# Four PSUM banks instead of two in the QKV projections, and six weight tiles per slot instead of seven in the attention

## What was changed

The QKV and V matmuls rotate over four PSUM banks, and a matmul waits for the copy-out four before it instead of two before it. Each slot in the attention emits six quantization units instead of seven. What is not emitted in a slot comes in later slots; whatever is left after the last chunk is emitted behind it.

```diff
@@ Q and K
-            b = idx % 2
-            if idx >= 2:
-                wait("tensor", "e_qkv", idx - 1)
+            b = idx % 4
+            if idx >= 4:
+                wait("tensor", "e_qkv", idx - 3)
@@ V
-            b = idx % 2
-            if idx >= 2:
-                wait("tensor", "e_v", idx - 1)
+            b = idx % 4
+            if idx >= 4:
+                wait("tensor", "e_v", idx - 3)
@@ in the attention, at the end of a head pair
             if _wsum_done[0] and p < 7:
-                drain_wq(7)
+                drain_wq(6)
             if qc >= 1 and p < 7:
                 drain_wt(4)
```

## The program it belongs to

```python
x = L0_attn_x                                   # (8, 2048, 1024)
qkv = grouped_linear(x, w_qkv, None)            # 8 groups of 128 -> 384
attn = softmax(q @ k.T)                         # 16 heads, q scaled by 1/8
x = _layernorm(x + grouped_linear(attn @ v, w_proj, b_proj))
# _bitlinear(x, w) = _act_quant(x) @ _weight_quant(w).T
gate = silu(_bitlinear(x, w_gate))              # 1024 -> 4096
up = _bitlinear(x, w_up)
x = _layernorm(x + _bitlinear(gate * up, w_down))
```

## Where the time went without the edit

| what | value |
|---|---|
| time, median of 2 runs | 2158.96 us (2158.04 to 2159.88) |
| the profiled execution's own time | 2152.57 us |
| its span on the slowest core | 2149.5 us |
| TensorE matmuls busy | 1349.2 us (63%) |
| VectorE busy | 924.3 us (43%) |
| ScalarE busy | 948.9 us (44%) |
| mean granted TensorE clock, by core | 0.838 to 0.842 |

### Its profile

How to read it: one execution, slowest core, us unless ns; L and a number is a source line. 1 busy time by engine, 2 the same in 40 slices (tenths; PEclk the granted TensorE clock), 3 DMA queues, 4 the chain that set the end, 5 groups by cost and what they waited for, 6 DMA issues and landing times.

```text
span 2149.5 us, 20608 instructions; the slowest of 8 cores (2138.6 to 2149.5 us)
## 1 busy us (share of the span) xinstructions
PE 1349.2 (63%) x5502; PEld 463.5 (22%) x5502; DVE 924.3 (43%) x1742; ACT 948.9 (44%) x1079; POOL 44.8 (2%) x84
## 2 busy tenths in 40 slices
PE   0057667566737762046773699954999746676682
PEld 0001111111111110011111244421444312222230
DVE  1138840635576434375206544444444441203023
ACT  2267888488828883028881121255112352011011
POOL 0000000000001000000000000000000000000000
PEclk9999888688858886558885799986999968999896
DMA  6789950136772888854302533334244425676762
GB/s 184 219 247 311 329 177 1 40 98 184 212 192 85 218 213 225 223 147 137 99 1 50 134 76 79 79 98 137 56 95 96 108 98 156 166 212 185 182 211 82
DMA packets 371458, 314.02 MB, mean 146 GB/s; under 512 B 296593, under 2 KB 298641, under 8 KB 369298
## 3 DMA queue, kind: packets, MB, share of 16 engines
q1 hardware_dynamic: 339712, 234.97, 42.0%
q10 hardware_dynamic: 23186, 48.38, 6.5%
q0 software_dynamic: 8448, 29.37, 3.7%
HBM read 161.49 MB, written 83.89 MB: 114 GB/s over the span
## 4 chain that ended last, share of the span: by engine, by line
PE 39%; DMA 19%; DVE 13%; ACT 13%; SPq 7%; issue 7%; ACTq 2%; DVEq 1%; POOLq 0%
PE ps L84 39%; ACT A L84 12%; DVE A L84 10%; SPq L84 7%; DMA A<-wg 3%; DMA A<-wd 2%; DMA wdt_sb<-wdqT_s 2%; DMA A<-wu 2%; DVE ln_sb L84 2%; DMA wtstage<-wdq_s 2%; DMA A<-wqkv 2%; ACTq L84 2%; DMA A<-wproj 1%; DMA wdq_s<-A 1%; DMA xre_f<-xp_s 1%
## 5 line engine op out<-in xcount | busy, mean ns | idle before, releaser
L84 ACT ACTIVATE A<-ps,cst_sb 128x1024 bf16<-128x1024 f32 (+1 forms) x544 | 553.3, 1104 | 279.2 <-DVE A L84 189.9
L84 PE MATMUL ps<-A,A 64*128 64x512 bf16 (+1 forms) x2048 | 531.8, 434 | 204.0 <-ACT A L84 179.5
L84 PE MATMUL ps<-wg_sl,xqT 128*128 128x512 bf16 x1024 | 267.1, 408 | 113.2 <-DVE h L84 100.0
L84 PE MATMUL ps<-wdt_sb,hqT 128*128 128x512 bf16 x1024 | 240.5, 394 | 104.8 <-DMA wdt_sb<-wdqT_s 49.1
L84 PEld LDWEIGHTS ps<-A,A 64*128 64x128 bf16 (+1 forms) x2048 | 125.8, 106 | 608.2 <-issue 605.0
L84 ACT ACTIVATE A<-ps,scg 128x512 f32<-128x512 f32 x128 | 87.9, 687 | 332.2 <-PE ps L84 310.2
L84 DVE SCALAR_TENSOR_TENSOR h<-ps,scu,A 128x512 bf16<-128x512 f32 x128 | 96.1, 751 | 217.4 <-ACT A L84 213.2
L84 PEld LDWEIGHTS ps<-wg_sl,xqT 128*128 128x128 bf16 x1024 | 104.0, 103 | 252.0 <-issue 145.7
L84 DVE TENSOR_SCALAR A<-A 128x1024 f32<-128x1024 f32 (+1 forms) x208 | 144.3, 694 | 31.9 <-DVE A L84 17.0
L84 DVE TENSOR_SCALAR A<-A,wsc 128x1024 f32<-128x1024 f32 x96 | 72.3, 753 | 192.9 <-DMA A<-wg 77.1
L84 PE MATMUL ps<-wproj_sb,A 64*128 64x128 bf16 x256 | 36.4, 274 | 188.3 <-DVE A L84 188.3
(11 more groups left out here) (66 smaller groups left out, 704.4 us busy)
## 6 DMA issues: line engine op xcount, KB each, us to landing
A<-wg SPq DMA_DIRECT2D x64, 512.0 KB, 6.1
A<-wu SPq DMA_DIRECT2D x64, 512.0 KB, 5.7
A<-wd SPq DMA_DIRECT2D x64, 512.0 KB, 5.7
wdt_sb<-wdqT_s SPq DMA_DIRECT2D x128, 256.0 KB, 3.4
hq_s<-h ACTq DMA_DIRECT2D x16, 1024.0 KB, 3.9
A<-x SPq DMA_DIRECT2D x16, 512.0 KB, 6.1
xt_s<-A POOLq DMA_DIRECT2D x16, 512.0 KB, 4.0
A<-xt_s ACTq DMA_DIRECT2D x16, 512.0 KB, 3.3
```

The source lines that it names most:

```text
L84: ins = getattr(eng, meth)(*args, **kw)
```

## Measured

| | before | after |
|---|---|---|
| time, median | 2161.41 us (2157.36 to 2178.06, 10 runs) | 2100.03 us (2092.47 to 2106.95, 11 runs) |
| the profiled execution's own time | 2152.57 us | 2101.15 us |
| its span on the slowest core | 2149.5 us | 2098.4 us |

What follows compares the result with a forecast made beforehand. It took ScalarE to bind Q, K and V, and late VectorE, in chunk 2 paced by loads and transposes, the chunk ends. Savings of 13 + 11 + 25 = 49 us gave 2110 us, range 2096 to 2128.

Steps and rivals of the forecast that it cites:

- the likeliest case: Whole kernel: faster by over 2%, below 2115.8 us, given a chance of 0.66.
- The sum: Whole kernel: 13 us from Q, K and V, 11 from chunk 1 and 25 from chunk 2 make 49 us.
- The three places: Q, K and V, chunk 1 and chunk 2, each on the path to the end: 13, 11 and 25 us off.
- Q, K and V: predicted 13 us: Making Q, K and V: four banks end most mutual waits of TensorE and ScalarE, idle 17.8 us; 13 us off.
- ScalarE should bind alone; it keeps small gaps: Q, K and V with four banks: ScalarE alone sets the pace with small gaps left, so 13 us off.
- Chunk 1: predicted 11 us: End of chunk 1: with five units fewer VectorE is no longer late for the reciprocal opening the projection; 11 us off.
- Chunk 2: predicted 25 us: End of chunk 2: seven units fewer at 3.3 to 3.6 us, transposes costing the same; 25 us off.
- the lighter start: Start of chunk 2: taken as lighter, so 25 us was chosen from 23 to 25 us.
- Chunk 3: predicted no loss: Chunk 3: twelve postponed units and four transposes fit, 24 units at most 120 us within 190 us of attention; nothing comes back.
- most of VectorE's lateness in chunk 2 would stay: End of chunk 2: VectorE some 95 us late at the pace of loads and transposes; most of the wait stays after 25 us off.

## Looking back

### Why the prediction was right

The measured time, 2100.0 us, lies within 2096 to 2128, and the kernel became faster by over 2%, the likeliest case. The sum was 49 us; the stretches show 55 and the medians 61. **The main cause of the outcome is that two waits became shorter: ScalarE's for a free PSUM bank while Q, K and V are made (24.8 us), and that for VectorE, late behind the weight units at the ends of chunks 1 and 2 (11.3 + 21.2 = 32.5 us).** Q, K and V fell from 77.1 to 52.3 us, chunk 1 from 228.0 to 216.7 and chunk 2 from 306.4 to 285.2. With the four banks alone the kernel took 2140.65 us (ratio 0.9897), with six units per slot alone 2123.95 us (ratio 0.9827); the product is 0.973, the whole is 0.970. The three places and the way each acts were right. The sum is nearer than its terms: 12 us too few for Q, K and V stand against 4 too many in chunk 2.

**Q, K and V: predicted 13 us, measured 24.8.** This is the mis-sized term. The step was "ScalarE should bind alone; it keeps small gaps", with 13 of its 17.8 idle microseconds taken off, and its busy time held to be a floor. Both halves were too cautious. The idle time on core 0 fell from 16.7 to 1.0 us, so hardly any gaps were kept. And the busy time fell from 60.3 to 51.1 us for the same 112 copies, since a copy of 128 x 512 that is recorded with 0.69 us when it stands alone starts every 0.57 us in a row of eight. Of a lone copy's recorded duration some 0.11 us is hidden when the next one does not have to wait. The sum 15.7 + 9.2 = 24.9 us is the whole gain. By the Trainium skill, "ScalarE: Activation LUTs", section "What ACT_TABLE_LOAD costs", back-to-back activations overlap by about 93 ns; this trace shows 0.11 us for both kinds of copy, a little more. An estimate with that page's 93 ns on 111 followers would have put the busy time at 60.3 - 10.3 = 50 us; 51.1 was measured. A kernel with three banks supports the mechanism. Two banks gave one result per 48 / 64 = 0.75 us for Q and K, half the round trip of a bank; a third of that round trip, 0.50 us, is below the 0.53 us from start to start that ScalarE takes when it never waits. With three banks Q and K indeed took 34.9 us, as with four (34.7), and Q, K and V together 55.4 us. The 3 us that are missing against four banks lie in V, where TensorE's granted clock was also lower; the two are not separated.

**Chunk 1: predicted 11 us, measured 11.3.** VectorE started its reciprocal 13 us after the attention's last transfers had been issued, of which 2 us were taken as needed. With five units fewer VectorE waits for the transfer instead (6.3 us on core 0), and the round fell as said. That the figure fits so well is partly luck: on the mean of the cores the start lay 14.2 us after the issue before and 3.1 us after the change, so both the lateness and the transfer's share were put a little too low. With six units alone the chunk took 217.2 us, with two banks as with four.

**Chunk 2: predicted 25 us, measured 21.2.** The mechanism was right: seven units fewer in front of the projection and the same six pauses for transposes. The size was a little off, as the price of a unit was taken as 3.3 to 3.6 us and the upper end was used "with the lighter start". The start was no lighter (60.3 us before, 60.8 after, up to the end of VectorE's first pause). A cycle of seven units took 34.1 us on the mean of the cores and one of six 31.1: 3.0 us per unit, six times, and 3.5 us in the last cycle. The pace in a row without pauses is 3.46 us, so the pause comes out at 34.1 - 7 x 3.46 = 9.9 us with seven units and 10.3 with six. Why it grew by 0.4 us is not settled.

**Chunk 3: predicted no loss, measured 1.0 us.** VectorE's idle time before the last reciprocal fell from 95.7 to 43.7 us, so the postponed units and transposes were really under the attention. The feed-forward part kept its 940 us.

**What of the wait stayed.** The prediction said that most of VectorE's lateness in chunk 2 would stay and laid the pace to the loads and the four transposes between them. ScalarE's wait there is still 98.8 us on average, against 27.7 us after chunk 0, where nothing is late: 71 us lost. With the transposes moved to chunk 3 it was 35.8 us, so 63 of the 71 us are the six pauses. Part of the pauses comes from the program's own rule that a transpose may start only when one of two buffers has been stored back. In the kernel after, core 0, the sync queue's waits for that between 640 and 880 us (total, times, longest):

```profile
SPq L82 <- DMA wdqT_s<-wtstage: 27.8, 6, 5.2
```

No run tried more than two such buffers.

With the transposes moved the kernel took 2057.3 us, and not the 2040 us expected, for 17 transposes ended up in one row of 60.4 us on the sync queue, and the first weights of the feed-forward part waited behind them (chunk 3 took 16.1 us more).

### What to carry to other kernels

When an engine works in short bursts with waits between them, its recorded busy time may not be a floor: compare the start-to-start distance in an unbroken row with the duration of one that stands alone, and take off both the idle time and the overlap. Background work put into an in-order stream costs by the slot it stands in, not by its amount: count, per slot, what stands before the next thing on the critical path, on the engine and on the queue that feeds it. Moving it to a later stretch is free as long as both have idle time there; with the transposes moved to chunk 3, VectorE had it and the queue had not.

### What the runs showed of the hardware that was not expected

- Four DMA transposes in the sync queue held up the loads behind them so that VectorE paused by 10 us each time, though they carry 1 MB in all and the units' loads 0.5 MB each at 3.46 us. Part of the 10 us is the wait for the two buffers shown above.
- The granted TensorE clock in the V stretch was 1.00 with two banks, 0.83 with four and 0.50, the 1.2 GHz level, with three (cores 0, 0 and 5), after Q and K at 0.99 to 1.00. Before it fell TensorE had made the 64 results of Q and K in 35 us; with two banks they took 49, and the clock did not fall. With four banks ScalarE still set the pace: V took 16.9 us at 0.82 and 16.8 us at 0.90. With three banks it took 19.7 us at 0.50 and 18.8 us at 0.69.
